# Products that nobody reads between the small products of two graph-attention layers

## What was changed

Four products of 512 columns are issued per step, two behind `look_up` and two behind `best_of`. Their operands are the row of numbers 0 to 127 read as 16-bit values, their result goes to a PSUM bank of its own, and nothing waits for them or reads them. To free that bank, the accumulators of `best_of` and `look_up`, so far four banks, become halves of two banks.

```diff
+STREAMED = 4
...
-        best_ps, look_ps = ([ph.psum(f"{x}{u}", [P, 512]) for u in range(2)] for x in ("best_ps", "look_ps"))
+        small_ps = [ph.psum(f"small_ps{u}", [P, 512]) for u in range(2)]
+        best_ps, look_ps = ([small_ps[u][:, cols(x, 256)] for u in range(2)] for x in range(2))
+        spare_ps = ph.psum("spare_ps", [P, 512])
         sums_ps = [ph.psum(f"sums_ps{u}", [P, 512]) for u in range(4)]
...
+            def stream(n):
+
+                some = mem.iota[:, :].bitcast(BF16)
+                for _ in range(n):
+                    pe.matmul(spare_ps[:, :].rearrange("p (a n) -> p a n", a=2), some[:, 0:P],
+                              some.unsqueeze(1).broadcast_to([P, 2, 2 * P]), start=True, stop=True)
+
             for j in range(-3, STEPS):
                 if exists(j):
                     sum_of(j)
                 if exists(j + 2):
                     look_up(j + 2)
+                stream(STREAMED // 2)
                 if exists(j + 3):
                     best_of(j + 3)
+                stream(STREAMED // 2)
```

## What the kernel has to compute

```python
def gat_layer(x, src, dst, W, a_src, a_dst, bias, heads, out_ch):
    n = x.shape[0]
    xW = (x @ W).reshape(n, heads, out_ch)
    alpha_s = jnp.sum(xW * a_src, axis=-1)
    alpha_d = jnp.sum(xW * a_dst, axis=-1)
    e = jax.nn.leaky_relu(alpha_s[src] + alpha_d[dst], SLOPE)
    m = jax.ops.segment_max(e, dst, num_segments=n)
    w = jnp.exp(e - m[dst])
    z = jax.ops.segment_sum(w, dst, num_segments=n)
    alpha = w / z[dst]
    out = jax.ops.segment_sum(xW[src] * alpha[:, :, None], dst, num_segments=n)
    return out.reshape(n, heads * out_ch) + bias
...
h = jax.nn.elu(gat_layer(x, src, dst, W1, a_src1, a_dst1, b1, H, C))
return gat_layer(h, src, dst, W2, a_src2, a_dst2, b2, 1, F_DIM)
```

## The kernel as it stood

| | before |
|---|---|
| median of 3 runs | 11640.6 us (11637.05 to 11660.76) |
| profiled execution, own time | 11639.81 us |
| its span | 11637.3 us |
| mean granted clock of TensorE | 0.709 |
| TensorE busy (PE) | 8580.0 us, 74% |
| VectorE busy (DVE) | 5154.4 us, 44% |
| ScalarE busy (ACT) | 2938.8 us, 25% |
| GpSimd busy (POOL) | 6277.7 us, 54% |

### Its profile

The page is one execution under the profiler, slowest core; times in us unless marked ns, Lnnn a source line. Parts: engine busy times, 40 slices in busy tenths (PEclk is TensorE's granted clock), DMA queues, the critical chain, the costliest instruction groups (busy, mean ns, idle before and its releaser), DMA issues. The chain is left out here.

```text
span 11637.3 us, 144586 instructions
## 1 busy us (share of the span) xinstructions
PE 8580.0 (74%) x29642; PEld 6425.7 (55%) x29642; DVE 5154.4 (44%) x19209; ACT 2938.8 (25%) x8312; POOL 6277.7 (54%) x6501
## 2 busy tenths in 40 slices
PE   0840566785666876775777778768899996999996
PEld 0420344443444435664565553445788885888885
DVE  8264222202453113444222228753666665555555
ACT  0210000120000210002222124444566663444442
POOL 4777777777777777775544450110654440544431
PEclk8975778887778987896555579879665665555555
DMA  1310333444554444443222120001443331433332
GB/s 42 118 63 1 103 101 101 128 143 146 161 169 131 149 140 123 123 127 101 78 67 62 57 83 15 8 9 49 134 112 102 94 93 42 120 105 95 89 84 82
DMA packets 640705, 1090.10 MB, mean 94 GB/s; under 512 B 241840, under 2 KB 321744, under 8 KB 638992
## 3 DMA queue, kind: packets, MB, share of 16 engines
q0 software_dynamic: 275968, 646.67, 19.8%
q1 hardware_dynamic: 364048, 435.89, 11.7%
HBM read 863.36 MB, written 218.68 MB: 93 GB/s over the span
## 5 line engine op out<-in xcount | busy, mean ns | idle before, releaser
L900 PE MATMUL rel_sum_sums_ps<-rel_sum_rows,rel_sum_onehot 128*128 x5856 | 1810.0, 469 | 1407.5 <-ACTq L821 1216.2
L857 POOL DMA_INDIRECT rel_sum_rows<-rel_table,packed x2352 | 2351.3, 1000 | 754.1 <-issue 715.6
L900 PEld LDWEIGHTS rel_sum_sums_ps<-rel_sum_rows,rel_sum_onehot 128*128 128x128 f32 x5856 | 1324.2, 235 | 1803.1 <-issue 1579.6
L2016 PE MATMUL attend_sums_ps<-attend_weighed,attend_onehot 128*128 128x260 f32 (+1 forms) x3904 | 1723.5, 617 | 20.7 <-issue 13.3
L607 PE MATMUL rel_product_ps<-rel_w,rel_turned 128*128 128x512 f32 (+1 forms) x3000 | 1270.4, 581 | 303.5 <-DVE rel_out L629 152.2
L1940 POOL DMA_INDIRECT x_nodes<-rows,packed x784 | 744.9, 950 | 1104.4 <-SPq L1932 664.2
L2016 PEld LDWEIGHTS attend_sums_ps<-attend_weighed,attend_onehot 128*128 128x128 f32 x3904 | 1168.0, 313 | 271.4 <-issue 17.7
L1940 POOL DMA_INDIRECT x_nodes<-head_rows,packed x784 | 759.9, 969 | 827.4 <-SPq L1932 522.2
L857 POOL DMA_INDIRECT mean_sum_rows<-table,packed x784 | 771.5, 984 | 805.4 <-SPq L824 519.8
L607 PEld LDWEIGHTS rel_product_ps<-rel_w,rel_turned 128*128 128x128 f32 x3000 | 588.6, 201 | 947.7 <-issue 628.6
L942 DVE TENSOR_TENSOR acc<-acc,rel_sum_sums_ps 128x256 f32 (+1 forms) x732 | 308.0, 421 | 1683.6 <-PE rel_sum_sums_ps L900 1682.9
(11 more groups left out here) (328 smaller groups left out, 11251.6 us busy)
## 6 DMA issues: line engine op xcount, KB each, us to landing
rel_table<-rel_out SPq DMA_DIRECT2D x600, 256.0 KB, 3.4
x_nodes<-key_rows SPq DMA_DIRECT2D x392, 256.0 KB, 3.3
rel_sum_key_row<-key_rows SPq DMA_DIRECT2D x196, 256.0 KB
rel_sum_rows<-rel_table,packed POOLq DMA_INDIRECT x2352
rel_sum_erow<-edge_rows SPq DMA_DIRECT2D x196, 132.0 KB
rel_edge_rows<-in_attr SPq DMA_DIRECT2D x98, 256.0 KB
slots<-packed,dst_bucket POOLq DMA_INDIRECT x784, 2.1
edge_rows<-rel_edge_rows,src_bucket POOLq DMA_INDIRECT x784
```

Of the source, the lines that this page charges most:

```text
L857: pool.indirect_dma_start(rows[:, n % (DEEP * GROUP), 0:D], None, table, bass.IndirectOffsetOnAxis(at.packed[:, n, 0:1], 0)).then_inc(land ...
L900: ins = pe.matmul(sums_ps[j % 4][:, 0:width], onehot[:, j % HOTS, cols(k, P)], rows[:, bass.ds(first + k, 1), :].rearrange("p a c -> p (a ...
L2016: ins = pe.matmul(sums_ps[j % 4][:, 0:W], onehot[:, j % 4, cols(k, P)], weighed[:, j % 2, k, :, :].rearrange("p h c -> p (h c)"), start=(k ...
```

## Expected

The prediction took TensorE at a low clock to set the pace in both attention layers. Steps of 6.28 and 6.74 us were to become 4.8, 244 x (1.48 + 1.94) = 834 us less: 10,805 us, range 10,620 to 11,300.

## Measured

The kernel now needs 5.5% less time.

| | before | after |
|---|---|---|
| median | 11639.01 us (4 runs) | 11000.11 us (4 runs, 10993.09 to 11009.91) |
| ratio to before | | 0.9448 (95% interval 0.9431 to 0.9464) |
| span of the profiled execution | 11637.3 us | 10991.3 us |
| mean granted clock of TensorE | 0.709 | 0.81 |
| first attention layer, first to last start of the sums | 1520 us | 1314 us |

The kernel is 639 us faster. The two attention layers gave 206 and 438 us, together 644 us of the 646 us that the spans differ by.

What follows compares the result with a forecast made beforehand.

Steps and rivals of the forecast that it cites:

- the banks priced at nothing: In both attention layers, sharing of banks between the small accumulators was priced at nothing.
- The feared other side: Attention layers: clock stays 1.2 GHz, four products add at least 1.9 us to each of 488 steps; 12,560 us; slower 0.13.
- the low end of a bound: Four 512-column products per attention step: 0.95 to 1.9 us at the high clock; the low end was expected.
- 834 us: Forecast saving over both attention layers: 244 x (1.48 + 1.94), from steps of 6.28 and 6.74 us down to 4.8.
- about 4.4 us of TensorE: TensorE's work per attention step at the high clock: old work 3.42 us, half of 6.84, plus the added products.
- The window at clock 0.83 that the prediction quoted: A first-layer window of 20 us before the change: 96 TensorE records, four steps, TensorE idle for a tenth.
- the allowance in the 4.8 us: Attention step after the change: about 4.4 us of TensorE, taken as 4.8 us with waits and some low-clock stretches.

## Looking back

### Why the prediction was nearly right, and where it fell short

**The main cause.** Before the change TensorE sat at its lower level, 1.2 GHz, for most of both attention layers: the mean granted clock was 0.61 in the first and 0.51 in the second. The four products of 512 columns per step brought it to 0.95 and 0.94, and the layers from 1520 and 1640 us to 1314 and 1202 us. In the kernel before itself, a step wholly at the low level took 6.88 us in the first layer and 6.84 in the second (medians), and a step wholly at the high level 4.77 and 4.24. The new banks without the products gave 11615.88 us beside 11631.08 us for the kernel before, 15 us at most. Products of 16 columns in the same places gave a clock of 0.69 and 0.56 and 142 us. So most of the gain of 639 us hangs on the 512 columns, through the clock. That forecast held: the direction, the mechanism, the range (10,620 to 11,300 us), and the banks priced at nothing. The feared other side, a clock that stays low while the products are paid for, did not come.

**The price of the products** was to be 0.95 us per step at the high clock, as the low end of a bound. It is 0.86 us, two pairs of 0.43 us.

**Why the clock rises.** The prediction said that long columns are missing where the small groups stand, and that the change puts them there. As a claim on the place this step was wrong, though it did not hurt the sum. With all four products behind the sums, where TensorE has its longest columns anyway, the clock was 0.92 and 0.96, and the kernel took 10951.58 us, less than with the products between the small groups. That they stand between them is not needed. Why products of 512 columns bring the clock up, and products of 16 columns a little, these runs do not show.

**The size.** The prediction took 834 us, 639 came. The term that was too small is the length of a step after the change: "about 4.4 us of TensorE" at the high clock, rounded up to 4.8 us for waits and low stretches. On the mean it is 5.38 us in the first layer and 4.93 in the second, which over 244 steps each makes 142 and 32 of the 195 us that were missing. TensorE's old work was about right: half of 6.84 us, 3.42, where the second layer shows at most 3.44 (with all four products behind the maxima a step of 4.30 us, less 0.86). But TensorE's work alone does not set the step. VectorE and TensorE form a ring, in which each waits for the other in turn: maxima, VectorE's chain to the raised tops (each node's highest score so far), look_up, then two of the added products, then the next maxima. Steps wholly at the high clock have a median of 5.12 us in the first layer and 4.59 in the second. In the kernel before, the few steps at the high clock (34 and 5 of 243) already took 4.77 and 4.24 us: the ring was there, hidden by the low clock in most steps. One of them, in the first layer, took 4.73 us (8791.92 - 8787.19), with TensorE idle for 0.93 us ahead of look_up:

```profile
8787.19 2.00 PE L2016 MATMUL attend_sums_ps<-attend_weighed,attend_onehot 128*128 128x260 f32 x8
8790.12 1.05 PE L2027 MATMUL attend_look_ps<-att_pair,attend_hot_t 128*128 x8 [0.93 <-issue]
8791.03 1.04 PE L2038 MATMUL attend_best_ps<-attend_ends,attend_onehot 128*128 128x16 f32 x8
8791.92 3.31 PE L2016 MATMUL attend_sums_ps<-attend_weighed,attend_onehot 128*128 128x260 f32 x8
```

Two of the four added products lengthen it by about 0.35 us. With all four moved behind the maxima, out of the ring, the medians fell to 4.78 and 4.30 us and the kernel took 10884.48 us: 116 us less than 11000.11, or 108 us when each is taken against the kernel before that ran beside it, of the 195 us that were missing. The window at clock 0.83 that the prediction quoted had the hint: four steps in 20 us, 5.0 us each, with TensorE idle for a tenth.

The ring (5.12 and 4.59 us, 4.86 on the mean) used up all of the allowance in the 4.8 us. The layers' means, 5.38 and 4.93 us, lie above the medians since the clock still falls at times (0.95 and 0.94 on the mean, so about a tenth of each layer is at the low level) and some steps are longer at the high clock too. What makes these longer was not tested.

### What to carry to other kernels

Read the granted clock beside TensorE's busy share, stage by stage: a TensorE that is busy all the time at 0.5 is a candidate for added long products, if a step at the high clock would be shorter by more than they cost. Work out that step from the stretches which already ran at the high clock, not from halves of busy time: a wait that the low clock hides, as this ring, can come up when the clock does. Put products that nobody reads where TensorE waits anyway (here behind the maxima, while VectorE works) and not between two links of a ring.

### What the runs showed of the hardware that was not expected

- A TensorE that the profile shows as busy all the time can stay at 1.2 GHz: the second layer before was busy for 1633.52 of 1640 us at a mean clock of 0.51. The page "TensorE: Matmul & The Clock Gate" of the Trainium skill says that the gate follows how busy the PE has been recently (section "Part 1: The HAM clock gate", under "What's actually happening"). By that page, if the profile's busy share is taken for how busy it was, this layer would have run at 2.4 GHz. The trace shows 0.51, and the measurement decides: the profile's busy share, with modelled ends, did not tell the clock here.
- Four products of 16 columns per step, which made a step at the low clock longer by about 0.1 us (6.84 to 6.95 us in the second layer), brought the clock from 0.61 to 0.69 and from 0.51 to 0.56, and the time down by 142 us. Why is open.
- The place of the long products in the step made little difference to the clock: 0.95 and 0.94 with two behind each of the small groups, 0.92 and 0.96 behind the sums, 0.93 and 0.97 behind the maxima.
